# Routing, expert steps and result additions placed differently over the eight head pairs of a two-layer kernel

## The chip, the cores and the metric

The kernel runs on one core of one Trainium2 chip. The metric is device microseconds of one execution, the median of several. One profiled execution gives the page and the trace.

## What is computed

Two layers. The first adds to x (1024 tokens, 256 wide) an attention and a mixture of experts, both of the normalised x; the change touches only this layer.

```python
xn = layernorm(x)
# attention, 16 heads of 64, values of 128 (8 pairs of heads here)
z = cumlogsumexp(s);  g = exp(z shifted - z);  p = exp(s - z)
ok_t = q_t . (running sum of k, p, with decay g);   pv = softmax(ok)
o_t  = pv_t . (running sum of p, v, with decay g)
x += (rmsnorm(o) * w * silu(xn @ Wg)) @ Wo
# experts: 64, the 8 likeliest of each token
c = one_hot(top_8(softmax(xn @ gate))) * weight
x += sum over e of c[:, e] * (silu(xn @ g_e) * (xn @ u_e)) @ d_e
```

The second layer (another attention, dense units, 32 experts) follows on the sum and stays as it is.

## The kernel before

**Attention.** The 16 heads are worked on in eight pairs (0 to 7), each a `body(pair)` on every engine. A pair on PE is: transposes of kT, eT, rT for the eight tiles of 128 tokens (L742); recursion A, eight tiles of scores (L753), outputs (L797, L800) and state (L803), where DVE masks (L1481) and makes ok (L1507); the middle, with v projections, the s, k, q projections of the next pair, transposes of pv, the output product of the pair before (L717, L728; pair 0 has dummies, L837) and g projections, all L650 where they are projections; and recursion B, eight tiles (L753, L868, L871, L874), where ACT copies and squares the outputs. The last pair has its own output product behind B.

**Routing.** Logits (L634) are made ahead of the first projections. DVE takes the softmax, the top eight of each token (L1386, L1389) and `chosen`; PE counts with 72 products how many tokens chose the expert before (L676); DVE makes from it a slot in a list of 192 rows per expert, the weights, and a flag `over_p` for lists that are too long (L1397 to L1413), then the running sum and reciprocals for pair 0 (L1371, L1374). POOL scatters the token numbers to `listed` in DRAM, one indirect DMA for each of 8 tiles and 8 places (L493); SP reads them back as `list_i`, PE transposes (L884), DVE writes `idx`. In pair 0's A, DVE also picks the weights by slot, three operations of 512 a tile (slot_weights, L1468 to L1470).

**Experts.** Pairs 1 to 4 are a loop with 16 steps a pair, one for each tile of A and of B, 64 in all. A step: gathered tokens of expert s+2 are transposed (tokens_T, L692) and copied by ACT; the down product of expert s (L775); gate and up of s+1 (L703); ACT's tanh, two DVE products, a DVE copy of the result, a store by SP, the load of another expert's weights by SP, and the gathers by POOL (L477), some steps ahead.

**Combining.** Pairs 5 and 6 are a loop that gathers, for each tile of tokens and each of 8 places, the expert's result row (POOL, L535, 32 a pair) into two halves of `yg` and adds it, weighted, to `acc` (DVE, L1499): four additions behind the maximum in the middle, four behind the output product, three with each tile of B. Pair 7 has neither.

Each engine runs its own stream in the order written, and waits on semaphores; POOL and SP are in order too.

## Time and profile before

| | us |
|---|---|
| median of 3 runs | 1144.27 (1143.61 to 1150.74) |
| profiled execution, as a run | 1146.55 |
| its span, first to last instruction | 1144.8 |
| PE busy | 974.1 (85%) |
| DVE busy | 686.0 (60%) |
| POOL busy | 487.9 (43%) |
| ACT busy | 373.9 (33%) |

The page gives the busy time of each engine, the share in 40 slices, the clock that PE was granted, and the chain of work that ended last. A stretch between two times (from the span's start) can be asked for with the busy time of each engine in it. In this trace the stages of a pair are told by the first product of each kind. Pairs start with their transposes at 69.01 (pair 0), 168.94, 277.67, 384.96, ..., 682.36 (pair 6) and 763.66 (pair 7); the second layer's first statistics are at 853.04.

### The profile page before, as it was taken

Reading aid. Unit: us, or ns where it says so; the run is one execution under the profiler, and the core shown is the slowest. Engines: PE = TensorE matmul, PEld = TensorE weight load, DVE = VectorE, ACT = ScalarE, POOL = GpSimd, SP = SyncE. Lnnn points to the kernel's source line nnn. Section 1 sums busy time; section 2 is a strip of 40 time slices with the busy share of each in tenths; the row PEclk is TensorE's granted clock in tenths of the full one; section 3 lists DMA queues with packets and bytes.
Section 4 is the critical chain, followed back from the end, with each engine's and each line's share of the span. In section 5 each row is a group of like instructions: output and inputs, shape, how many; then the busy total and the mean of one; then the engine's idle time right before and its main releaser. Section 6 shows DMA issues by size and latency. Waiting matters only on the chain.

```text
span 1144.8 us, 18284 instructions
## 1 busy us (share of the span) xinstructions
PE 974.1 (85%) x5561; PEld 833.3 (73%) x5561; DVE 686.0 (60%) x1408; ACT 373.9 (33%) x1114; POOL 487.9 (43%) x471
## 2 busy tenths in 40 slices
PE   4759739899999998999899779778848779999997
PEld 4638628778978896888797658557637668887786
DVE  4397604655466447645654785675246967655687
ACT  2112313224314431443143143041315645553221
POOL 3157766214603450453037348231011276662770
PEclk8667959999999999999999999898976789999999
DMA  5000035226603650564064122110019136675441
GB/s 188 1 1 1 1 74 163 70 62 202 191 27 113 202 167 0 163 201 117 21 182 135 46 60 82 46 47 1 1 62 392 35 110 183 185 162 123 140 138 37
DMA packets 66700, 118.25 MB, mean 103 GB/s; under 512 B 12049, under 2 KB 38802, under 8 KB 66642
## 3 DMA queue, kind: packets, MB, share of 16 engines
q1 hardware_dynamic: 48754, 78.73, 21.6%
q0 software_dynamic: 17888, 38.79, 13.7%
q8 instruction: 31, 0.51, 0.2%
q14 instruction: 27, 0.22, 0.1%
HBM read 91.18 MB, written 26.30 MB: 103 GB/s over the span
## 4 chain that ended last, share of the span: by engine, by line
PE 60%; DVE 16%; issue 10%; POOL 8%; ACT 3%; DMA 2%; DVEq 1%; ACTq 0%; POOLq 0%; SPq 0%
PE bank L650 9%; PE bank L703 7%; POOL listed L493 6%; PE bank L728 5%; PE bank L775 5%; PE bank L1040 4%; PE bank L897 3%; PE bank L753 3%; PE bank L1053 3%; PE bank L797 2%; PE bank L692 2%; PE bank L717 2%; PE bank L800 2%; PE bank L868 2%; PE bank L999 2%
## 5 line engine op out<-in xcount | busy, mean ns | idle before, releaser
L477 POOL DMA_INDIRECT room<-xn_rows,stage x138 | 126.2, 914 | 268.6 <-PE bank L692 232.8
L598 POOL DMA_INDIRECT xn<-xn_rows,row_of x80 | 85.7, 1071 | 43.4 <-PE bank L1030 29.3
L703 PE MATMUL bank<-xgT,room 128*128 128x192 f32 x520 | 96.6, 329 | 0.7 <-ACT xgT L1110 0.7
L703 PEld LDWEIGHTS bank<-xgT,room 128*128 128x128 f32 x520 | 89.1, 192 | 6.0 <-issue 0.9
L535 POOL DMA_INDIRECT room<-y_rows,stage x64 | 64.4, 1006 | 63.2 <-DVE acc L1499 44.1
L493 POOL DMA_INDIRECT listed<-token_id,slot_i x64 | 66.9, 1046 | 46.6 <-DVE slot_i L1413 27.4
L1481 DVE TENSOR_TENSOR masked<-bank,causal 128x256 f32<-128x256 f32 x128 | 53.4, 420 | 54.4 <-PE bank L753 54.1
L1171 ACT ACTIVATE th<-bank 128x512 f32<-128x512 f32 x32 | 19.1, 598 | 168.1 <-PE bank L650 164.9
L1488 DVE COPY y_sb<-bank 96x512 f32<-96x512 f32 x64 | 44.0, 687 | 48.2 <-PE bank L775 48.2
L1040 PE MATMUL bank<-wres,room 128*128 x320 | 67.7, 335 | 5.6 <-ACT room L1272 5.6
L868 PE MATMUL bank<-v_sb,masked 128*128 128x128 f32 x256 | 51.0, 286 | 22.7 <-DVE masked L1481 14.9
L868 PEld LDWEIGHTS bank<-v_sb,masked 128*128 128x128 f32 x256 | 40.4, 192 | 36.2 <-DVE masked L1481 13.9
L775 PE MATMUL bank<-room,hT_s 128*96 128x256 f32 x256 | 66.3, 381 | 0.0
L1429 DVE SCALAR_TENSOR_TENSOR sil_s<-sil_s,bank 128x192 f32<-128x192 f32 x65 | 23.0, 354 | 69.8 <-ACT sil_s L1117 69.8
L608 POOL DMA_INDIRECT room<-y_rows,slot_i x48 | 49.2, 1026 | 33.0 <-DMA y_rows<-room 18.7
L728 PE MATMUL bank<-wo_sb,goT 128*128 128x256 f32 x256 | 61.3, 400 | 0.2
L1374 DVE RECIPROCAL rT<-zT 128x128 f32<-128x128 f32 x64 | 59.3, 937 | 0.0
L728 PEld LDWEIGHTS bank<-wo_sb,goT 128*128 128x128 f32 x256 | 51.1, 203 | 9.1 <-DVE goT L1443 1.2
L1040 PEld LDWEIGHTS bank<-wres,room 128*128 128x128 f32 x320 | 51.7, 195 | 6.1 <-issue 5.8
L1117 ACT ACTIVATE sil_s<-bank 128x192 f32<-128x192 f32 x65 | 21.5, 330 | 106.1 <-PE bank L703 106.1
L797 PEld LDWEIGHTS bank<-ker,masked 128*128 128x128 f32 x256 | 42.3, 200 | 16.6 <-DVE ok L1507 7.0
L797 PE MATMUL bank<-ker,masked 128*128 128x64 f32 x256 | 49.3, 281 | 4.0 <-ACT sk_sb L1128 1.8
(294 smaller groups left out, 2588.4 us busy)
## 6 DMA issues: line engine op xcount, KB each, us to landing
room<-in_w SPq DMA_DIRECT2D x68, 384.0 KB, 3.8
y_rows<-y_sb SPq DMA_DIRECT2D x64, 192.0 KB
wres<-in_w SPq DMA_DIRECT2D x4, 2560.0 KB, 20.8
y_rows<-room SPq DMA_DIRECT2D x80, 128.0 KB, 2.7
wvg_sb<-in_wvg SPq DMA_DIRECT2D x8, 512.0 KB, 5.8
wqks_sb<-in_wqks SPq DMA_DIRECT2D x8, 384.0 KB, 5.6
wst<-in_wsw SPq DMA_DIRECT2D x8, 384.0 KB, 3.2
room<-xn_rows,stage POOLq DMA_INDIRECT x138, 3.1
```

What stands on the lines that cost most here:

```text
L477: g.indirect_dma_start(xg[0:HC, slot, h, :], None, xn_rows, bass.IndirectOffsetOnAxis(ap=stage[0:HC, col + h:col + h + 1], axis=0)).then_i ...
L493: g.indirect_dma_start(listed, bass.IndirectOffsetOnAxis(ap=slot_i[:, c, k:k + 1], axis=0), token_id[:, c:c + 1], None).then_inc(s_scat, 16)
L535: g.indirect_dma_start(yg[:, q % 2, k, :], None, y_rows, bass.IndirectOffsetOnAxis(ap=stage[:, 8 * q + k:8 * q + k + 1], axis=0)).then_inc ...
L598: g.indirect_dma_start(bx[:, n % RX, :], None, xn_rows1, bass.IndirectOffsetOnAxis(ap=row_of[:, n:n + 1], axis=0)).then_inc(s_bx[n % RX], 16)
L650: last = mm(o, lhs, rhs, start=i == 0, stop=i == len(terms) - 1)
L703: last = mm(GU[:, gu * CAP:(gu + 1) * CAP], wex[:, slot, w:w + P], xgT[:, par, k, :], start=k == 0, stop=k == KD - 1)
L728: last = mm(G[n % 2][:, c * D:(c + 1) * D], oT[:, h, t:t + P], wo_sb[:, h, :], start=h == 0, stop=h == 1)
L775: last = mm(YB[0:HC, h * D:(h + 1) * D], hT_s[:, par, h * HC:(h + 1) * HC], wex[:, s % RING, 4 * P:4 * P + D], start=True, stop=True)
L797: last = mm(o, masked[:, c % 2, h * P:(h + 1) * P], ker[:, c, 1, h * 64:(h + 1) * 64], start=True, stop=c == 0)
L868: last = mm(o, masked[:, c % 2, h * P:(h + 1) * P], v_sb[:, c, h * P:(h + 1) * P], start=True, stop=c == 0)
L1040: last = mm(o, bxT[:, n % 2, k, :], w[:, :, k, :], start=k == 0, stop=k == KD - 1)
L1374: V.reciprocal(rT[:, c * P:(c + 1) * P], zT[:, c * P:(c + 1) * P]).then_inc(s_rT, 1)
```

## The change

All of it is in the first layer.

- Routing is spread: logits stand behind the fourth of six projections; the running sum and two reciprocals come before them on DVE; the choice of experts (`choose(c)`) is cut into eight steps, one behind each tile of pair 0's A. Ranks come from two products of 512 columns, over counts that DVE has summed over tiles, behind tile 5. The product with the flag stands behind A.
- The lists: no scatter. For each tile of tokens DVE marks the row and POOL the column of each place (768 and 8 x 128 elements), and PE multiplies the marks, eight products a tile in pair 0's B, and so sums the token numbers into the list in PSUM (`fill_lists`). DVE copies it to `idx`. The zeroing of `listed`, its reading back and the copies to `stage` go.
- Expert steps are spread over five pairs, 1 to 5, 66 places with none at tiles 0, 3 and 6 of A (0 and 3 in pair 5). The first steps and the last are partial; no weights or tokens beyond expert 63 are loaded.
- slot_weights moves from pair 0's A to pair 1's A.
- Results are added in pairs 6 and 7, with the same places in the pair as before.
- All loops over pairs are written out.

```diff
-STEPS = 16
-EXPERT_PAIRS = E0 // STEPS
 EP = E0 + 4
-IDX = 2 * (E0 + 6)
+FIRST_EXPERT_PAIR, FIRST_COMBINE_PAIR = 1, 6
+
+
+def expert_steps():
+
+    places = [(p, s) for p in range(FIRST_EXPERT_PAIR, FIRST_COMBINE_PAIR) for s in range(2 * TT)
+              if s not in ((0, 3) if p == FIRST_COMBINE_PAIR - 1 else (0, 3, 6))]
+    assert len(places) == E0 + 2
+    return {place: i for i, place in enumerate(places)}
+
+
+STEP_AT = expert_steps()
...
+            def mark_columns(c):
+                if c >= 2:
+                    pool.wait_ge(s_list0, c - 1)
+                for k in range(TOP0):
+                    last = g.tensor_scalar(col_hot0[:, c % 2, k, :], upto128[:], col_at[:, c, k:k + 1], token_f[:, c:c + 1],
+                                           ALU.is_equal, ALU.mult)
+                last.then_inc(s_colhot, 1)
...
+                if t >= 2 and k % 4 == 0:
+                    pool.wait_ge(s_cadd, TOP0 * (t - 2) + k + 5)
...
                     pool.wait_ge(s_slot, 1)
                     for c in range(TT):
+                        mark_columns(c)
+                    scale_wo(pair)
+                    pool.wait_ge(s_idx, 1)
+                    pool.wait_ge(s_xnd, 16)
+                    for n in range(RING - 1):
+                        gather_tokens(n)
+                    return
+                for s in range(2 * TT):
+                    i = pair.step(s)
+                    if i is not None and i + RING - 1 < E0:
+                        gather_tokens(i + RING - 1)
+                    if pair.combine and s == 0:
                         for k in range(TOP0):
-                            g.indirect_dma_start(listed, bass.IndirectOffsetOnAxis(ap=slot_i[:, c, k:k + 1], axis=0),
-                                                 token_id[:, c:c + 1], None).then_inc(s_scat, 16)
...
-            logits(0, xnT0, gate0_sb, E0)
-
             pe.wait_ge(s_wl, 1)
+            pe.wait_ge(s_xh, 4)
             pe.wait_ge(s_xl, 4)
             for n in range(PRO):
+                if n == 4:
+                    logits(0, xnT0, gate0_sb, E0)
                 if n >= 4:
                     pe.wait_ge(s_gA, n - 3)
                 elif n >= 2:
                     pe.wait_ge(s_gD, n - 1)
                 project_sqk(n // 2, n % 2, G[n % 2])
 
-            pe.wait_ge(s_chosen, 1)
-            for c in range(TT):
-                for b in range(c + 1):
-                    last = mm(bank[7][:, c * E0:(c + 1) * E0], before_t[:] if b == c else ones[:, 0:P],
-                              chosen[:, b, :], start=b == 0, stop=b == c)
-            last.then_inc(s_rank, 1)
-
-            pe.wait_ge(s_flag, 1)
-            mm(bank[6][0:1, 0:1], over_p[:, 0:1], ones[:, 0:1], start=True, stop=True).then_inc(s_flag, 1)
-            pe.wait_ge(s_sh, 1)
...
+            def rank_in_lists():
+                pe.wait_ge(s_chosen, 1)
+                mm(bank[7][:], before_t[:], picked, start=True, stop=False)
+                mm(bank[7][:], ones[:, 0:P], ranks[1][:, 3:3 + TT, :], start=False, stop=True).then_inc(s_rank, 1)
+
+            def fill_lists(c):
+                pe.wait_ge(s_rowhot, c + 1)
+                pe.wait_ge(s_colhot, c + 1)
+                for k in range(TOP0):
+                    last = mm(GU[0:HC, 0:P], row_hot0[:, c % 2, k, :], col_hot0[:, c % 2, k, :],
+                              start=c == 0 and k == 0, stop=c == TT - 1 and k == TOP0 - 1)
+                last.then_inc(s_list0, 1)
...
+                    if i is not None and i >= 2:
+                        down_s(i - 2)
+                    if i is not None and 1 <= i <= E0:
+                        gate_up_s(i - 1)
...
+                    if pair.first and c == 5:
+                        rank_in_lists()
+
+
+                if pair.first:
+                    pe.wait_ge(s_flag, 1)
+                    mm(bank[6][0:1, 0:1], over_p[:, 0:1], ones[:, 0:1], start=True, stop=True).then_inc(s_flag, 1)
...
+                    if pair.first:
+                        if c == 0:
+                            pe.wait_ge(s_flagi, 1)
+                        fill_lists(c)
...
-            pe.wait_ge(s_listf, 1)
-            tr(YB[0:HC, 0:P], list_f[:], ident[:]).then_inc(s_lT, 1)
-            tokens_T(0, 32, 0, None)
-            gate_up_s(0, 16, 0, 1, None)
-            tokens_T(1, 32, 1, 1)
-            pe.wait_ge(s_idx, 1)
-            pair_bodies(pe, body)
...
+            dve.wait_ge(s_e, 1)
+            running_sum()
+            for c in range(2):
+                reciprocal_z(c)
+            dve.wait_ge(s_lg, 1)
+            lg = bank[3][:].rearrange("p (c e) -> p c e", c=TT)
+            link(V.tensor_reduce(rmax[:], lg, AX, ALU.max))
+            V.tensor_tensor(left[:], lg, wide(rmax[:], E0), ALU.subtract).then_inc(s_sh, 1)
             for hf in range(2):
...
+            def choose(c):
+                rank = bank[7][:].rearrange("p (c e) -> p c e", c=TT)
+                if c == 0:
+                    dve.wait_ge(s_ex, 1)
+                    link(V.tensor_reduce(rsum[:], prob[:], AX, ALU.add))
+                    link(V.reciprocal(rsum[:], rsum[:]))
+                    link(V.tensor_tensor(prob[:], prob[:], wide(rsum[:], E0), ALU.mult))
+                elif c == 1:
+                    for t in range(TT):
+                        last = V.max(top[:, t, :], prob[:, t, :])
+                    link(last)
+                elif c == 2:
+                    for t in range(TT):
+                        last = V.match_replace(left[:, t, :], top[:, t, :], prob[:, t, :], -1.0)
+                    link(last)
+                    link(V.tensor_scalar(picked, left[:], 0.0, None, ALU.is_lt))
+                elif c == 3:
+                    link(V.tensor_tensor(ranks[1][:, 4:12, :], picked, ranks[0][:, 3:11, :], ALU.add))
+                    link(V.tensor_tensor(ranks[2][:, 4:12, :], ranks[1][:, 4:12, :], ranks[1][:, 2:10, :], ALU.add))
+                    V.tensor_tensor(ranks[1][:, 4:12, :], ranks[2][:, 4:12, :], ranks[2][:, 0:8, :], ALU.add
+                                    ).then_inc(s_chosen, 1)
+                elif c == 4:
+                    link(V.tensor_tensor(comb0[:], prob[:], picked, ALU.mult))
+                elif c == 6:
+                    dve.wait_ge(s_rank, 1)
+                    link(V.tensor_scalar(fits[:], rank, float(CAP), None, ALU.is_lt))
+                    link(V.tensor_tensor(prob[:], comb0[:], fits[:], ALU.mult))
+                    link(V.tensor_tensor(over0[:], comb0[:], prob[:], ALU.subtract))
+                    link(V.tensor_tensor(left[:], rank, slot_of[:].unsqueeze(1).broadcast_to([P, TT, E0]), ALU.add))
+                elif c == 7:
+                    link(V.tensor_tensor(comb0[:], picked, fits[:], ALU.mult))
+                    link(V.tensor_tensor(left[:], left[:], comb0[:], ALU.mult))
+                    for t in range(TT):
+                        last = V.max(top[:, t, :], left[:, t, :])
+                    link(last)
+                    link(V.tensor_scalar(w8[:], top[:], 0.0, JUNK + 1.0, ALU.is_equal, ALU.mult))
+                    link(V.scalar_tensor_tensor(w8[:], top[:], -1.0, w8[:], ALU.add, ALU.add))
+                    V.tensor_copy(row_i[:], w8[:])
+                    link(V.tensor_scalar(col_at[:], w8[:], 1.0 / HC, -47.5 / HC, ALU.mult, ALU.add))
+                    link(V.tensor_scalar(col_at[:], col_at[:], 12582912.0, None, ALU.add))
+                    link(V.tensor_scalar(col_at[:], col_at[:], -12582912.0, None, ALU.add))
+                    V.scalar_tensor_tensor(row_at0[:], col_at[:], -float(HC), w8[:], ALU.mult, ALU.add).then_inc(s_slot, 1)
+                    link(V.tensor_tensor(comb0[:], picked, comb0[:], ALU.subtract))
+                    V.tensor_reduce(over_p[:], comb0[:].rearrange("p c e -> p (c e)"), AX, ALU.max).then_inc(s_flag, 1)
+
+            def mark_rows(c):
+                if c >= 2:
+                    dve.wait_ge(s_list0, c - 1)
+                V.tensor_tensor(row_hot0[:, c % 2, :, :], upto128[:, 0:HC].unsqueeze(1).broadcast_to([P, TOP0, HC]),
+                                wide(row_at0[:, c, :], HC), ALU.is_equal).then_inc(s_rowhot, 1)
...
+                    expert_back(c)
                     if pair.first:
+                        choose(c)
+                    if pair.off == 1:
+                        if c == 0:
+                            link(V.tensor_copy(fits[:], prob[:]))
                         slot_weights(c, 1)
...
                 if pair.first:
+                    dve.wait_ge(s_flag, 2)
+                    V.tensor_scalar(over_i[0:1, 0:1], bank[6][0:1, 0:1], 0.5, None, ALU.is_gt).then_inc(s_flagi, 1)
+                    for c in range(2):
+                        mark_rows(c)
...
+                    if pair.first and c < TT - 2:
+                        mark_rows(c + 2)
+                if pair.first:
+                    dve.wait_ge(s_list0, TT)
+                    V.tensor_copy(idx[0:HC, 0:P], GU[0:HC, 0:P]).then_inc(s_idx, 1)
```

On PE, between the projections and pair 0 (before: gate_sb is the logits' weight, L676 the ranks, L742 the first transposes), the program before has:

```order
L634 MATMUL bank<-gate_sb,v_sb 128x64 x16
L650 MATMUL bank<-xT_hi,wqks_lo 128x512 x2
...
L650 MATMUL bank<-xT_hi,wqks_hi 128x512 x2
L676 MATMUL bank<-chosen,before_t 128x64
L676 MATMUL bank<-chosen,ones 128x64
...
L681 MATMUL bank<-ones,over_p 1x1
L742 MATMUL bank<-ident,kT 128x128
```

and the program after:

```order
L631 MATMUL bank<-xT_hi,wqks_hi 128x512 x2
L615 MATMUL bank<-gate_sb,v_sb 128x64 x16
L631 MATMUL bank<-xT_hi,wqks_lo 128x512 x2
...
L730 MATMUL bank<-ident,kT 128x128
...
L657 MATMUL bank<-room,before_t 128x512
L658 MATMUL bank<-room,ones 128x512
L741 MATMUL bank<-qbd,kT 128x256
...
L786 MATMUL bank<-sk_sb,qbd 128x64
L798 MATMUL bank<-ones,over_p 1x1
L631 MATMUL bank<-wvg_hi,xT_lo 128x256 x2
```

The ranks and the flag have moved from ahead of the transposes to tile 5 of A and to the end of A. On PE in a tile of pair 0's B (eTb and pbd are the scores' inputs) the program after has:

```order
L741 MATMUL bank<-pbd,eTb 128x256
L857 MATMUL bank<-v_sb,masked 128x128
L860 MATMUL bank<-sv_sb,pbd 128x128
L857 MATMUL bank<-v_sb,masked 128x128
L860 MATMUL bank<-sv_sb,pbd 128x128
L863 MATMUL bank<-v_sb,ker 128x256
L664 MATMUL bank<-col_hot,row_hot 96x128 x8
```

The last row is new. On POOL, behind the copy of eT for pair 0, the program before has the scatters, and the one after the marks:

```order
L467 COPY eTb<-eT 128x1024
L493 DMA listed<-token_id,slot_i 20480x1 x64
L472 TENSOR_TENSOR wo_sb<-wo_raw,gnw_sb 128x512
L547 COPY stage<-idx 128x32
L477 DMA room<-xn_rows,stage 96x256 x10
```

```order
L472 COPY eTb<-eT 128x1024
L493 TENSOR_SCALAR col_hot<-upto,col_at,token_f 128x128 x64
L477 TENSOR_TENSOR wo_sb<-wo_raw,gnw_sb 128x512
L485 DMA room<-xn_rows,idx 96x256 x6
L472 COPY eTb<-eT 128x1024
```

Sixty-four indirect DMAs have given way to as many two-operation instructions in SBUF.

## Rows read from the trace of the kernel before

**Rows 1.** Stretches: start:end, length, busy (count) of PE, PEld, DVE, ACT, POOL; PEclk, DMA, GB/s.
```profile
34.64:69.01 34.37, 15.81 (x75) 15.55 (x75) 18.62 (x55) 0.83 (x1) 6.76 (x4) 0.56 0.00 1
74.87:95.82 20.95, 18.87 (x92) 15.93 (x91) 18.74 (x36) 2.33 (x8) 16.18 (x16) 0.69 0.03 2
83.00:95.00 12.00, 11.55 (x48) 10.24 (x48) 11.40 (x23) 1.06 (x4) 9.26 (x10) 0.50 0.02 0
95.82:125.62 29.80, 26.78 (x127) 21.62 (x126) 18.69 (x31) 7.22 (x11) 23.29 (x22) 0.87 0.02 1
125.62:145.60 19.98, 15.24 (x91) 11.71 (x89) 10.84 (x18) 8.72 (x43) 15.10 (x17) 1.00 0.02 1
145.60:168.94 23.34, 4.68 (x17) 4.04 (x18) 0.53 (x3) 1.71 (x7) 13.71 (x16) 0.55 0.33 80
168.94:277.67 108.73, 103.48 (x626) 90.88 (x625) 60.89 (x112) 37.29 (x108) 43.00 (x44) 0.97 0.40 115
281.84:314.21 32.37, 32.19 (x221) 29.78 (x219) 16.03 (x41) 10.35 (x26) 20.85 (x18) 1.00 0.70 210
314.21:350.11 35.90, 32.37 (x166) 26.65 (x165) 23.18 (x30) 7.56 (x12) 0.93 (x2) 0.95 0.08 23
350.11:384.96 34.85, 33.79 (x219) 30.81 (x218) 20.98 (x40) 15.76 (x63) 15.70 (x18) 1.00 0.55 158
660.40:682.36 21.96, 15.14 (x91) 11.74 (x90) 19.02 (x35) 8.72 (x43) 10.03 (x11) 1.00 0.25 71
682.36:763.66 81.30, 66.94 (x370) 53.48 (x369) 55.37 (x98) 23.71 (x76) 41.89 (x38) 0.95 0.21 61
768.57:782.77 14.20, 13.55 (x93) 10.73 (x91) 5.79 (x18) 3.48 (x10) 5.24 (x2) 1.00 0.00 0
782.77:811.54 28.77, 24.92 (x130) 20.99 (x130) 16.80 (x22) 5.10 (x8) 1.04 (x1) 0.88 0.01 1
811.54:853.04 41.50, 27.05 (x139) 21.34 (x137) 12.53 (x23) 10.24 (x49) 2.90 (x1) 0.88 0.00 0
```

**Rows 2.** Timeline before pair 0: start, length, engine, line, what, idle time before.
```profile
38.16 1.11 DVE L1386 MAX8 top<-prob 128x8 f32<-128x64 f32 x8
...
41.47 0.69 PE L676 MATMUL bank<-chosen,before_t 128*128 128x64 f32 x2 [6.86 <-DVE chosen L1391]
...
63.01 0.69 DVE L1406 TENSOR_REDUCE over_p<-comb 128x1 f32<-128x512 f32 x1
...
67.80 6.63 DVE L1374 RECIPROCAL rT<-zT 128x128 f32<-128x128 f32 x8
...
69.01 0.45 PE L742 MATMUL bank<-ident,kT 128*128 128x128 f32 x1 [5.07 <-DVE rT L1374]
```

**Rows 3.** Timeline, POOL and PE between pair 0 and pair 1.
```profile
161.12 0.92 POOL L477 DMA_INDIRECT room<-xn_rows,stage  x1 [0.31 <-issue]
...
164.05 0.90 PE L692 MATMUL bank<-ident,room 96*128 96x96 f32 x4 [5.39 <-DMA room<-xn_rows,stage]
```

**Rows 4.** Groups by line and shape, POOL then DVE: busy us, mean ns; idle before.
```profile
L455 POOL TENSOR_TENSOR wvg_lo<-wvg_sb,wvg_hi 128x1024 fp32r<-128x1024 f32 x8 | 19.0, 2369 | 33.2 <-ACT wvg_hi L1100 19.2 <-ACT wvg_hi L1145 13.8
...
L435 POOL TENSOR_SCALAR_AFFINE_SELECT ident<-ident 128x128 f32<-128x128 f32 x1 | 0.3, 282 | 0.0
...
L1499 DVE SCALAR_TENSOR_TENSOR acc<-room,w,acc 128x256 f32 x64 | 32.9, 514 | 7.3 <-DVE acc L1499 1.7 <-DVE zT L1371 0.5
...
L1518 DVE TENSOR_TENSOR ok<-ok,mx 128x1024 f32<-128x1024 f32 x8 | 11.2, 1403 | 0.3
...
L1706 DVE TENSOR_TENSOR h_room<-upto,stats 128x768 fp32r<-128x768 f32 x8 | 7.6, 954 | 0.0
```

**Rows 5.** Timeline, PE with six list products in the second layer.
```profile
897.12 0.86 PE L962 MATMUL bank<-h_room 128*128 128x80 f32 x6 [1.44 <-DVE h_room L1709]
```

**Rows 6.** Timeline in pair 5, POOL and DVE meeting in SBUF.
```profile
618.90 1.82 POOL L455 TENSOR_TENSOR wqks_lo<-wqks_sb,wqks_hi 128x768 fp32r<-128x768 f32 x1
...
619.17 2.65 DVE L1518 TENSOR_TENSOR ok<-ok,mx 128x1024 f32<-128x1024 f32 x1
```

420 lines of the change are left out of this document (155 added, 265 removed).

## The prediction

> **What bounds the kernel now.** I read the page's busy shares first (PE 85%, DVE 60%, POOL 43%), which say that PE is the engine to follow, then the chain that ended last, whose costliest stranger is POOL's scatter at L493, and then cut the span into stretches at the first product of each stage [rows 1]. The reader should see two holes in PE's work and a regular pattern behind them. The first hole is 34.64 to 69.01: 34.4 us between the last projection and pair 0's first transpose. Inside it DVE chooses experts, PE makes 72 rank products of 64 columns from 41.5 on, and DVE makes the flag at 63 and slots, and only then the running sum and the reciprocals that pair 0 waits for [rows 2]. The second hole is 145.60 to 168.94: pair 0 is done, and PE waits while POOL issues the last of 64 scatters, the list comes back, is transposed, and the first tokens are gathered at 161 and land for T at 164.05 [rows 3]. From there PE is full: in an expert pair A takes 32.37 us with PE busy 32.19, B 34.85 with 33.79 [rows 1].
>
> **Where the 34 us before pair 0 go.** The six projections end at 34.64 now. In the new order the first waits for the last piece of xT_lo instead of for the logits, and the logits stand between the fourth and the fifth; I allow 1.3 us, so 36. Placing q's second half I put at two 512-wide operations, 1.4 (37.4), the six reciprocals that DVE left for after it 6 x 0.83 = 5.0 (eight took 6.63 [rows 2]), the last transposes and the first score 0.6: first score at 43.0 instead of 74.87, **-31.9**.
>
> **Pair 0's A.** Now DVE sets its pace: three 512-wide operations of 0.69 (about 0.72 apart [rows 2]) per tile for the slot weights, 20.95 us in all. In the new code choose() sits there. With 512-wide ones at 0.72 (1.1 where I put the spread operand higher), eight MAX8 at 1.11 [rows 2], eight replacements put at 1.5 and small ones at 0.25: step 0 2.1, step 1 1.15, step 2 2.15, step 3 2.15, step 4 0.7, step 5 none (PE adds two rank products of 512 columns, about 1 together), step 6 2.9, step 7 5.6 to the flag; with 0.6 for mask and ok per tile, and PE's own 1.8 as the floor (14.20/8 in pair 7 [rows 1]). The mask of tile 7 comes at 16.8 after the first score. But PE's flag product now stands between A and the v projections and waits for the end of step 7: 16.8 + 0.65 + 2.9 + 0.3 + 5.6 + 0.3 = 26.6. What queues behind that product is all of PE: v, s, k, q. So this stretch gets longer, **+5.6**, and PE is idle about 8 us in it.
>
> **Pair 0's middle.** 29.80 now. DVE adds two mark_rows of 768 elements (0.95 each [rows 4]) ahead of the dummies' releases: **+1.9**, 31.7. B starts at 43.0 + 26.6 + 31.7 = 101.3 (now 125.62).
>
> **Pair 0's B and the list.** Now 19.98 + 23.34 = 43.3. The scatters and the trip through DRAM go. PE adds eight list products per tile. Six of 80 columns took 0.86 [rows 5], of which a pitch of about 0.11 each counts, so 0.9 for eight. PE's busy 15.24/8 = 1.9 per tile plus 0.9 gives 2.9, since its waits for ACT (0.5 a tile) fall under the new products: 23.5 for eight tiles. Fill c needs POOL's eight marks for tile c, and marks c+2 start only after fill c. The trace has no such POOL operation. Below: the 128x128 one-input form, 0.28; above: an eighth of the 2.37 of 1024 elements with two inputs, 0.30, and as much again for what an instruction costs apart from its elements, 0.6 [rows 4]. I take 0.36, nearer the form of the same shape with one input. Eight are 2.9 a tile, just PE's own pace. POOL cannot work while it is kept out of SBUF: at 618.90 it ran a subtraction to 620.72, and DVE's 1024-wide operation that started at 619.17 took 2.65, where all eight of its kind take 11.2 [rows 4], so the other seven 1.22 each: it ended 1.1 us after POOL's [rows 6]. If DVE's mark_rows (0.95, two SBUF inputs) keeps POOL out as well, the period is 3.8 and B 2.9 + 6 x 3.8 + 0.9 = 26.6. I take 27.0, and the range 23.5 (marks at 0.28) to 2.9 + 6 x 5.75 + 0.9 = 38 (at 0.6). After the last fill the list is copied to idx, and two gathers issue and land some 4 us later (161.12 to 164.05 for the second alone [rows 3]), while PE makes pair 1's transposes (4.17) and a plain tile (1.8): hidden, by about a microsecond. Without that cover it costs 4 us. **-16.3**.
>
> The Trainium skill ("SBUF — State Buffer", § Who interferes with whom) says that a VectorE instruction with two SBUF inputs and a GpSimd one that reads SBUF exclude each other for the whole instruction. It speaks against marks on POOL beside marks on DVE; the trace agrees at the one place above. By the rule B is 26.6, without it 23.5.
>
> **Pairs 1 to 5.** Experts now take 16 steps in each of four pairs; in the new code 13, 13, 13, 13 and 14. In A an expert tile is 32.37/8 = 4.05, a plain one 1.78. A with five experts: 5 x 4.05 + 3 x 1.78 = 25.6, and 0.7 for masks that come late behind y copies, 26.3. Pairs 2 to 4: 4.17 + 26.3 + 35.90 + 34.85 = 101.2 each. Pair 1 also carries the slot weights on DVE: 2.16 + 2.1 of its own = 4.3 in an expert tile against PE's 4.05, 2.75 in a plain one against 1.8. DVE leads by little, and PE's clock may fall as it did from 83 us on in pair 0, at this sort of tile: half for all of 83.00 to 95.00 [rows 1]. I allow 2 us: 4.2 + 28.3 + 36.5 + 34.85 = 103.9. Pair 5: six experts in A (28.5), and B without the last two T and one gate/up (-2.0): 101.5. Sum 509.0, where 168.94 to 682.36 is 513.4: **-4.4**.
>
> **Pairs 6 and 7.** Pair 6 stays the kind of 682.36 to 763.66, 81.3; its gathers no longer wait for the weights of experts that don't exist, or for stage copies: **-0.5**. Pair 7 becomes a combining one. Each addition is 0.51 [rows 4]; four stand in front of g on DVE, which now waits for tanh there, +1.7 on 28.77; its B grows as 21.96 stands to 19.98, +2.1 on 41.50. **+3.8**.
>
> **Sum.** -31.9 + 5.6 + 1.9 - 16.3 - 4.4 - 0.5 + 3.8 = -41.8. The profiled execution has a span of 1144.8 us and took 1146.55 as a run, so 1.75 lie around the span; it would go to 1103.0 and 1104.75. The median of the three runs shown is 1144.27, 2.3 under that execution. The second layer is untouched. Against the median: 1144.27 - 41.8 = 1102.5.
>
> **Rivals.**
> - Marks and clock: POOL's marks take 0.5 to 0.6 each, PE idles between fills, its clock falls in B or in pair 1's A, where an expert tile at half clock costs twice 4.05. For: 0.50 granted from 83 us. Against: 1.00 through all of B now. B 34 to 38 and pair 1 +3: +10 to +14, about 1114.
> - Marks free: 0.28 each, no exclusion, no clock loss in pair 1, and choose()'s tail overlaps more: -3.5 - 2 - 3, about 1094.
> - Routing doesn't leave the path: pair 0 waits on DVE for choose() so long, at half clock, that only half of the first term stays: 1102.5 + 16, about 1118.
> - Slower: straight-line code. Five pairs that were loop bodies are now read once. If each new page of instructions stopped PE as long as a landing, 2.9 us [rows 3], 41.8/2.9 = 14 stops decide it; twice that gives 1144 + 41 = 1185. Against: pair 0 is straight-line now, and its stops all have a releaser by name. The Trainium skill ("Runtime: NRT & Kernel Launch", § Instruction fetch mechanics) says that reading ahead works in a straight line and that branches break it; by that the unrolling costs nothing. In the row, B of the loop body that ends at 384.96 is busy 33.79 of 34.85, so the branches cost little either.
>
> **How the numbers follow.** The forecast case 0.5, marks and clock 0.2, marks free 0.18, half of it lost 0.08, slower 0.02, other 0.02. 1102.5 is the first case. From 1088, which is the marks-free case with the 0.7 a pair and most of pair 7's 3.8 taken back as well, to 1120, above the second and third, leaves about 2 in 10 out. One per cent, 11.4 us, is what can be told from no change: faster 0.96, same 0.02, slower 0.02.
>
> **What would show it.** First score at 43, the v projections at 70, pair 0's B from 101 to 128, pair 1's first expert tokens without a wait, pair 6's first transpose near 637, the second layer's statistics at 811. It is wrong if the list products come at a period over 4 us, if PE's clock is at half in B of pair 0 or A of pair 1, or if plain tiles between expert tiles cost clearly more than 1.8.

## The result, and the profile after

| | before | after |
|---|---|---|
| median, us (4 runs each) | 1147.19 (1143.61 to 1150.74) | 1119.09 (1118.36 to 1123.44) |
| ratio | | 0.9767, 95% interval 0.9735 to 0.9798 |
| profiled execution: time, span | 1146.55, 1144.8 | 1119.16, 1117.4 |
| mean granted clock | 0.918 | 0.931 |

The change makes the kernel 2.3% faster. The forecast was 1102.5 us in a range of 1088 to 1120. The direction holds, and the time lies inside the range by 0.9 us; the size does not hold: 41.8 us were to go and the span shows 27.4. Some 14 us are missing, and the stretches of the trace find them. These answer to [rows 1], of the kernel after, in order: the first projection to the first score; pair 0's A, middle and B, and of B the last 25 us; pair 1's A and middle; pairs 2, 5, 6 and 7. Columns as there.

```profile
20.41:39.55 19.14, 17.21 (x92) 13.57 (x93) 14.59 (x17) 7.45 (x13) 5.11 (x3) 0.91 0.46 172
39.55:64.14 24.59, 15.45 (x99) 11.71 (x97) 20.18 (x72) 2.54 (x9) 1.39 (x2) 0.91 0.06 19
64.14:97.55 33.41, 28.71 (x127) 22.95 (x126) 17.76 (x29) 7.23 (x11) 12.16 (x15) 0.81 0.00 1
97.55:142.54 44.99, 27.14 (x156) 23.04 (x154) 16.39 (x23) 9.75 (x48) 40.67 (x49) 0.76 0.00 1
118.00:143.00 25.00, 15.26 (x77) 13.00 (x77) 6.71 (x11) 4.51 (x23) 24.09 (x30) 0.64 0.00 1
147.55:180.21 32.66, 25.70 (x156) 23.19 (x155) 27.69 (x50) 7.40 (x19) 23.19 (x19) 0.90 0.30 85
180.21:216.20 35.99, 32.30 (x166) 26.50 (x166) 25.54 (x34) 7.56 (x12) 0.00 (x0) 0.95 0.06 17
250.97:352.36 101.39, 95.27 (x579) 83.71 (x576) 56.94 (x103) 34.26 (x102) 33.16 (x31) 0.97 0.39 114
553.83:655.01 101.18, 94.76 (x577) 82.96 (x576) 57.73 (x105) 34.10 (x102) 22.94 (x20) 0.98 0.33 99
655.01:736.57 81.56, 67.71 (x370) 54.80 (x369) 53.95 (x92) 22.93 (x71) 45.46 (x41) 0.93 0.27 81
736.57:825.91 89.34, 68.70 (x381) 55.50 (x380) 53.36 (x100) 22.50 (x78) 39.32 (x34) 0.91 0.16 46
```

Set against the terms of the forecast (us, change against before, up to the second layer's statistics):

| term | forecast | measured | missed by |
|---|---|---|---|
| first score, 74.87 to 39.55 | -31.9 | -35.3 | -3.4 |
| pair 0's A, 20.95 to 24.59 | +5.6 | +3.6 | -2.0 |
| pair 0's middle, 29.80 to 33.41 | +1.9 | +3.6 | +1.7 |
| pair 0's B with the list, 43.32 to 44.99 | -16.3 | +1.7 | **+18.0** |
| pairs 1 to 5, 513.42 to 512.47 | -4.4 | -1.0 | +3.4 |
| pair 6, 81.30 to 81.56 | -0.5 | +0.3 | +0.8 |
| pair 7, 89.38 to 89.34 | +3.8 | 0.0 | -3.8 |
| sum | -41.8 | -27.1 | +14.7 |

One row carries the miss. In it GpSimd is busy 40.67 of 44.99 us and TensorE 27.14, with a granted clock of 0.76. In the line's own view of the marks, with durations in ns:

```profile
L493 POOL TENSOR_SCALAR col_hot<-upto,col_at,token_f x64: 782/786/1556, 62.7 to 140.3; 128x128 fp32r<-128x128 f32 x64
its engine sat idle before it (us, times) until:
  PE bank L664: 25.1, 1
  DVE row_at L1409: 24.7, 1
who waited for it (us, times):
  PE bank L664: 16.9, 6
```

A mark takes 0.786 us, where the forecast took 0.36 from [rows 4] and had 0.6 as its upper end. TensorE waited for them six times. Another line of this view matters as much, the third: GpSimd sat idle for 25.1 us in one piece, until tile 0's list products. The timeline shows where, here GpSimd's part of it:

```profile
62.75 13.55 POOL L493 TENSOR_SCALAR col_hot<-upto,col_at,token_f 128x128 fp32r<-128x128 f32 x16 [24.75 <-DVE row_at L1409]
101.42 3.10 POOL L493 TENSOR_SCALAR col_hot<-upto,col_at,token_f 128x128 fp32r<-128x128 f32 x3 [25.12 <-PE bank L664]
```

TensorE's part, with the flag's product and the list products, eight a tile, which answer to [rows 5]:

```profile
64.02 0.19 PE L798 MATMUL bank<-ones,over_p 128*1 128x1 f32 x2 [7.00 <-DVE over_p L1411]
...
100.31 1.01 PE L664 MATMUL bank<-col_hot,row_hot 128*96 128x128 f32 x8
102.78 1.00 PE L664 MATMUL bank<-col_hot,row_hot 128*96 128x128 f32 x8
108.88 0.87 PE L664 MATMUL bank<-col_hot,row_hot 128*96 128x128 f32 x8 [3.28 <-POOL col_hot L493]
115.42 1.51 PE L664 MATMUL bank<-col_hot,row_hot 128*96 128x128 f32 x8 [3.86 <-POOL col_hot L493]
121.96 0.87 PE L664 MATMUL bank<-col_hot,row_hot 128*96 128x128 f32 x8 [1.51 <-POOL col_hot L493]
...
141.23 1.51 PE L664 MATMUL bank<-col_hot,row_hot 128*96 128x128 f32 x8 [2.86 <-POOL col_hot L493]
...
149.87 0.50 PE L675 MATMUL bank<-ident,room 96*128 96x96 f32 x4
```

Tiles 0 and 1 are 2.47 us apart, and most of those from tile 2 on 6.54 (115.42 to 121.96): eight marks at 0.786 are 6.3. The two buffers were marked by 76.3, and GpSimd then had nowhere to write until tile 0's products ended, 25 us later. The same eight products take 0.87 us in some tiles and 1.51 in others. That is the clock: the granted one is 1.00 over the eight at 108.88 and at 121.96, and 0.50 over those at 115.42. From 118 to 143 us it is 0.64 on average. The last row answers to [rows 3]: the first gathered tokens are transposed without a wait, as forecast.

The view also holds two smaller places: TensorE waits 7.00 us for the flag, and in pair 1's A VectorE is busy 27.69 us against TensorE's 25.70. There it meets GpSimd, as in [rows 6]. VectorE in the timeline:

```profile
150.45 1.86 DVE L1463 TENSOR_TENSOR prob<-left,top 128x512 f32<-128x512 f32 x1
152.34 0.69 DVE L1464 TENSOR_TENSOR prob<-prob,fits 128x512 f32<-128x512 f32 x1
...
156.50 2.95 DVE L1449 TENSOR_TENSOR ss<-ss,rs 128x16 f32<-128x16 f32 x1
159.48 0.17 DVE L1450 TENSOR_TENSOR ss<-ss,rs 128x16 f32<-128x16 f32 x1
```

GpSimd over the same time:

```profile
150.71 1.05 POOL L472 COPY eTb<-eT 128x1024 f32<-128x1024 f32 x1
...
157.06 2.35 POOL L460 TENSOR_TENSOR wvg_lo<-wvg_sb,wvg_hi 128x1024 fp32r<-128x1024 f32 x1
```

A comparison that takes 0.68 us in the other seven tiles took 1.86 beside a copy. A product of 16 elements took 2.95, where the same product on the next line takes 0.17; it ended within 0.1 us of GpSimd's subtraction. It had begun 0.56 us before that subtraction, while GpSimd was still issuing a gather (156.11 to 157.03); what held it in that time these rows don't show.

### The profile page after: what moved, and what is told of

Read it like the earlier page. It is cut to its first block, busy times and chain, and to the rows that moved or that the text cites. A ratio compares the mean times of both kernels' runs of the same rounds, so it can differ in the third digit from the quotient of the medians.

```text
span 1117.4 us, 16557 instructions
## 1 busy us (share of the span) xinstructions
PE 959.9 (86%) x5540; PEld 822.4 (74%) x5540; DVE 697.8 (62%) x1421; ACT 372.0 (33%) x1111; POOL 464.5 (42%) x451
## 4 chain that ended last, share of the span: by engine, by line
PE 63%; DVE 22%; POOL 6%; issue 4%; ACT 3%; DMA 1%; DVEq 0%; POOLq 0%
PE bank L631 11%; PE bank L685 7%; PE bank L718 6%; PE bank L693 5%; PE bank L1025 4%; PE bank L741 4%; POOL col_hot L493 3%; PE bank L882 3%; PE bank L1038 3%; PE bank L783 2%; PE bank L707 2%; DVE pbd L1534 2%; DVE qbd L1341 2%; PE bank L786 2%; PE bank L857 2%
## 5 line engine op out<-in xcount | busy, mean ns | idle before, releaser
L485 POOL DMA_INDIRECT room<-xn_rows,idx x128 | 119.8, 936 | 321.3 <-PE bank L675 297.1
L500 POOL DMA_INDIRECT room<-y_rows,row_i x64 | 64.5, 1007 | 55.7 <-DVE acc L1491 36.1
L493 POOL TENSOR_SCALAR col_hot<-upto,col_at,token_f 128x128 fp32r<-128x128 f32 x64 | 53.2, 844 | 49.9 <-PE bank L664 25.1
L718 PE MATMUL bank<-wo_sb,oT 128*128 128x256 f32 x256 | 63.5, 410 | 0.2 <-issue 0.2
L718 PEld LDWEIGHTS bank<-wo_sb,oT 128*128 128x128 f32 x256 | 52.8, 210 | 9.8 <-issue 2.0
L857 PEld LDWEIGHTS bank<-v_sb,masked 128*128 128x128 f32 x256 | 43.0, 199 | 20.6 <-ACT th L1166 11.5
L1163 ACT COPY o_sb<-bank 128x256 f32<-128x256 f32 x64 | 23.8, 372 | 92.7 <-PE bank L860 78.7
L783 PEld LDWEIGHTS bank<-ker,masked 128*128 128x128 f32 x256 | 41.3, 193 | 16.3 <-DVE ok L1499 13.0
```

Source lines behind the costliest of these rows:

```text
L485: g.indirect_dma_start(xg[0:HC, n % RING, h, :], None, xn_rows, bass.IndirectOffsetOnAxis(ap=idx[0:HC, 2 * n + h:2 * n + h + 1], axis=0)). ...
L493: last = g.tensor_scalar(col_hot0[:, c % 2, k, :], upto128[:], col_at[:, c, k:k + 1], token_f[:, c:c + 1], ALU.is_equal, ALU.mult)
L500: g.indirect_dma_start(yg[:, t % 2, k, :], None, y_rows, bass.IndirectOffsetOnAxis(ap=row_i[:, t, k:k + 1], axis=0)).then_inc(s_yg[2 * (t ...
L718: last = mm(G[n % 2][:, c * D:(c + 1) * D], oT[:, h, t:t + P], wo_sb[:, h, :], start=h == 0, stop=h == 1)
L783: last = mm(o, masked[:, c % 2, h * P:(h + 1) * P], ker[:, c, 1, h * 64:(h + 1) * 64], start=True, stop=c == 0)
L857: last = mm(o, masked[:, c % 2, h * P:(h + 1) * P], v_sb[:, c, h * P:(h + 1) * P], start=True, stop=c == 0)
```

## The experiments

Each ratio is to the kernel before on the same chip. The profiled executions are compared by stretch, since whole times also move with other things: in the runs built on the changed kernel, pair 0's transposes begin between 34.2 and 36.8 us, and the stretches in which the clock falls to 0.50 lie elsewhere in each. The changed kernel itself, run a second time below, came out 3.9 us higher. "Changed" is the kernel after.

### The price of a mark

```
-  last = g.tensor_scalar(col_hot0[:, c % 2, k, :], upto128[:], col_at[:, c, k:k + 1], token_f[:, c:c + 1],
-                         ALU.is_equal, ALU.mult)
+  last = g.tensor_scalar(col_hot0[:, c % 2, k, :], upto128[:], col_at[:, c, k:k + 1], None,
+                         ALU.is_equal)
```

> A GpSimd column mark takes 0.786 us, is 128x128, and does two operations (equal to the column number, times the token's number). Here it does only the first, so the list holds counts instead of token numbers and the gathers fetch other rows: as many, of the same size. If the price of a mark sets pair 0's second eight steps (44.99 us), they shorten by 48 marks (six tiles that wait for a buffer) times the fall of the price: with a mark of 0.28 us by 24 us, to 21, with one of 0.6 us by 9 us, to 36, and the time falls by as much. If a second operation costs GpSimd nothing, a mark stays at 0.78 us and the time stays within 1 us. Rival: TensorE's low clock in these steps (0.50 in parts) or the list products set them; then the steps stay at 43 to 45 us although the marks get shorter.

Measured: 1115.04 us (1112.03 to 1117.81), ratio to before 0.9727 (0.9686 to 0.9768). The marks in the view of their line:

```profile
L493 POOL TENSOR_SCALAR col_hot<-upto,col_at x64: 597/603/1380, 65.6 to 135.1; 128x128 fp32r<-128x128 f32 x64
```

The stretch of B:

```profile
99.78:136.55 36.77, 23.48 (x155) 19.82 (x154) 16.16 (x23) 9.71 (x48) 32.90 (x49) 0.91 0.00 1
```

This kernel leaves out the factor, so its lists are wrong, but it does as many gathers of the same size. The second operation, with its operand, is 0.183 us of a mark's 0.786. 48 x 0.183 = 8.8 us were due, and B fell by 8.2: the price of the marks sets B. The clock rose with it (0.76 to 0.91) and TensorE's busy time fell from 27.14 to 23.48 us, so the low clock followed the waits; it did not set B. The median is only 4.0 us below the changed kernel's, less than half of what was expected of the whole time; in the profiled execution B began 2.2 us later (99.78 for 97.55) and the span fell by 7.1.

### More buffers at the same price

```
-  col_hot0 = sb("col_hot0", 2, TOP0, P, dt=F32R, stack=marks0)
+  col_hot0 = [col_oT[:, 0], col_oT[:, 1], col_oT[:, 2], col_xn[:, 0], col_xn[:, 1], col_xg[:, 0], col_xg[:, 1]]
...
-                if c >= 2:
-                    pool.wait_ge(s_list0, c - 1)
+                if c >= 7:
+                    pool.wait_ge(s_list0, c - 6)
```

The seven lie in room that oT, the expert outputs, xn and the gathered tokens otherwise use. From tile 3 on the marks also wait, once, until xn is stored and the flag is made.

> The marks keep their price (64 x 0.786 = 50.3 us), but the column marks get seven buffers instead of two, so GpSimd no longer stands idle from 76.3 to 101.4 us. Price and buffers theory: GpSimd marks from 62.7 to about 113 to 116 us without a stop, the list products of tiles 0 to 6 find their marks made, and pair 0's second eight steps fall from 44.99 to 26 to 29 us, near the 27.0 of the prediction; the middle (33.41) grows by 0 to 3 us, since VectorE's two-input operations there now run beside the marks. Time down by 14 to 18 us. Rival contention: each VectorE operation of the middle waits for a mark, the middle grows by 5 or more and the gain is under 10 us. Rival clock or list products: the second eight steps stay above 38 us and the gain is under 6 us.

Measured: 1102.99 us (1095.36 to 1107.98), ratio 0.9592 (0.9530 to 0.9653). The stretch of B:

```profile
102.07:126.96 24.89, 20.08 (x155) 17.96 (x154) 16.65 (x24) 9.65 (x48) 24.45 (x28) 0.96 0.01 2
```

TensorE's list products in the timeline:

```profile
104.83 1.00 PE L673 MATMUL bank<-col_oT,row_hot 128*96 128x128 f32 x8
107.31 1.00 PE L673 MATMUL bank<-col_oT,row_hot 128*96 128x128 f32 x8
...
119.68 1.01 PE L673 MATMUL bank<-col_xg,row_hot 128*96 128x128 f32 x8
125.66 1.51 PE L673 MATMUL bank<-col_oT,row_hot 128*96 128x128 f32 x8 [3.58 <-POOL col_oT L502]
```

B fell by 20.1 us, to 24.89, a microsecond below the expectation. Its natural pace is 2.47 us a tile; only the last tile, the one whose buffer is used twice, still waits. The middle did not grow (32.04), although GpSimd marked all through it. The marks now run from 68.6 to 125.5 us without a stop, 57 us for 64. That is the new floor: at this price the list cannot be complete earlier than 57 us after the routing.

The expectation had 64 x 0.786 = 50.3 us. The rest is what the marks pay beside VectorE. Those of two of the buffers in the view of their line:

```profile
L502 POOL TENSOR_SCALAR col_xn<-upto,col_at,token_f x16: 787/798/2407, 88.4 to 103.2; 128x128 fp32r<-128x128 f32 x16
```

The longest, 2.41 us from 95.34, lies beside a VectorE running sum of 2.32 us (94.82 to 97.14); nine more took 1.14 to 2.29, most of them beside the 0.95 us row marks.

The whole time fell by 16.1 us in the medians, with a wide spread, and the profiled span by 11.1 only. In that execution pair 0's A took 27.92 us (24.59 in the changed kernel) at a granted clock of 0.76 for 0.91, and pair 1's A 34.50 (32.66) at 0.80 for 0.90, which took back 5.2 us. Why the clock fell there, this trace does not show.

### The flag's product behind the projections

```
-                if pair.first:
-                    pe.wait_ge(s_flag, 1)
-                    mm(bank[6][0:1, 0:1], over_p[:, 0:1], ones[:, 0:1], start=True, stop=True).then_inc(s_flag, 1)
                 pe.wait_ge(s_wl, pair.at(2, 2))
...
                             project_sqk(i, hf, G[n % 2])
+                if pair.first:
+                    pe.wait_ge(s_flag, 1)
+                    mm(bank[6][0:1, 0:1], over_p[:, 0:1], ones[:, 0:1], start=True, stop=True).then_inc(s_flag, 1)
                 pe.wait_ge(s_pv, pair.at(1, 1))
```

> The one product of TensorE that sums the overflow flag stands behind the v, s, k and q projections instead of ahead of them in pair 0. TensorE waits 7.00 us for it now. Theory: the wait sits on the path, since VectorE then idles 7.72 us ahead of the clip that follows the s projection; first steps and middle of pair 0 together (24.59 + 33.41 = 58.0 us) fall by 5 to 7.5 us, and the time by 4 to 7. Rival: the second eight steps wait for GpSimd's marks of tiles 2 on, which begin only when the first list products end, so they shift with the start and nothing is given back: that also predicts the full gain. Rival no gain: VectorE's chain behind the choice (choice, maximum, subtraction, then exponential on ScalarE) ends last in any case, and the time stays within 1 us.

Measured: 1112.43 us (1107.75 to 1118.22), ratio 0.9705 (0.9650 to 0.9760). Pair 0's A and middle:

```profile
41.03:58.30 17.27, 15.13 (x96) 11.56 (x95) 13.27 (x49) 2.52 (x9) 0.00 (x0) 1.00 0.07 27
58.30:90.03 31.73, 25.67 (x129) 19.70 (x128) 24.40 (x52) 7.35 (x11) 13.59 (x16) 0.89 0.00 1
```

Together 49.0 us instead of 58.0, 1.5 more than the top of the expectation; the clock rose as well, in A from 0.91 to 1.00 and in the middle from 0.81 to 0.89. B stayed at 45.09. One product of one column, in the wrong place of TensorE's queue, cost 9 us in these two stretches; the whole time fell by 6.7 in the medians.

### The slot weights out of pair 1's A

```
-                    if pair.off == 1:
-                        if c == 0:
-                            link(V.tensor_copy(fits[:], prob[:]))
-                        slot_weights(c, 1)
...
+                if pair.first:
+                    link(V.tensor_copy(fits[:], prob[:]))
+                    slot_weights(0, 3)
+                elif pair.off <= 5:
+                    slot_weights(pair.off + 2, 1)
```

> The eight weight steps of VectorE (three operations, 2.06 us busy each) leave the first eight steps of pair 1: three go to pair 0's middle, ahead of the clip, where VectorE idles 7.72 us, and one each to that place of pairs 1 to 5, where it idles 3.67 us. Theory: pair 1's first eight steps fall from 32.66 to 25 to 27 us (pair 2's take 25.27), the middles of pairs 0 to 5 grow by 0 to 0.5 us each, and the time falls by 5 to 7 us. Rival: the middles grow by what is put in (2.06 us each, 16 in all), and the time rises by up to 9 us. Rival: pair 1's first steps are long by the clock (0.54 and 0.50 in two stretches) and keep over 30 us.

Measured: 1105.66 us (1104.42 to 1110.67), ratio 0.9634 (0.9595 to 0.9672). Pair 1's A:

```profile
149.78:172.03 22.25, 21.62 (x156) 20.13 (x155) 9.85 (x28) 7.40 (x19) 18.96 (x17) 1.00 0.41 116
```

A fell by 10.4 us, with the clock at 1.00 all through and TensorE's busy time down from 25.70 to 21.62. The middles of pairs 0 to 5 took 32.87, 35.99, 37.09, 35.88, 37.03 and 36.16 us; before the edit 33.41, 35.99, 37.10, 35.87, 37.01 and 36.16. The weights are free there. I had expected 25 to 27 from pair 2's A, but pair 1 has only its experts' first steps in A, so it could be shorter; the expectation was set by the wrong neighbour. The time was expected to fall by 5 to 7 us; it fell by 8.5 in the profiled spans and by 13.4 in the medians.

### Writing out the loops alone

```
-            with eng.Fori(0, EXPERT_PAIRS) as j:
-                body(Pair(j, 1, experts=True))
+            for j in range(EXPERT_PAIRS):
+                body(Pair(j, 1, experts=True))
```

This is the kernel before, with the same edit to every loop over pairs on every engine.

> The kernel before with nothing changed but that its loops over four pairs with experts and two pairs with results are written out on every engine; order, marks, scatters and waits stay. Theory of the prediction: writing out is worth next to nothing by itself, since the loop turns cost each engine only its branch, where it waits for others anyway: 0 to 4 us faster, so within 0.4%. Rival: the longer program is fetched late and the engines stall at it; the time rises by 10 us or more. Rival: a good part of the 27 us came from writing out; the time falls by 8 us or more.

Measured: 1138.50 us (1136.96 to 1142.48, 9 runs) beside 1149.40 for the kernel before, ratio 0.9909 (0.9880 to 0.9938). It is worth 0.6 to 1.2%, more than the 0.4% expected and against the instruction-fetch rival. By the medians (10.9 us) it meets the mark of the other rival, 8 us or more, that a good part of the gain is the writing out. Between the two traces pairs 0 to 6 are 5.7 us shorter, of which pair 5, where the expert loop ends and the one that adds results begins, has 4.5 (83.28 to 78.80), and pair 0's B 2.2; pairs 2 to 4 moved by at most 0.4. The two profiled spans differ by 4.1 us (1144.8 to 1140.7); where the rest lies, these two traces don't show. So between 4 and 11 of the change's 27 to 28 us may be the writing out and not the new places; no run of the changed kernel with its loops kept separates the two.

### The three edits together, in two forms

The first takes the seven buffers, the flag and the weights as above. The second has no weights in pair 0 and spreads all eight over pairs 1 to 5:

```
+                if 1 <= pair.off <= 5:
+                    first = (0, 0, 1, 3, 5, 7, 8)[pair.off]
+                    slot_weights(first, (0, 0, 1, 3, 5, 7, 8)[pair.off + 1] - first)
```

This gives 1, 2, 2, 2 and 1 weights to pairs 1 to 5, where the expectation below tells of two each in pairs 1 to 3 and one each in 4 and 5.

> The changed kernel with seven buffers for the column marks, the flag's product behind the projections, and the slot weights moved (three to pair 0's middle, one to each of pairs 1 to 5). If the gains of the three runs add: pair 0's second eight steps 25 us (-20), its first steps and middle 49 us (-9), pair 1's first steps 22 us (-10.4). But the flag's edit takes away the 7.7 us of VectorE's idleness that hid three weights in pair 0's middle, so up to 6.6 us come back there: sum -33 to -39 us, time 1080 to 1086. Rival: the marks of GpSimd now run beside a VectorE that has no idle time in the middle, each of its two-input operations waits for a mark in progress, the middle of pair 0 grows by over 8 us and the time stays above 1092.

> As the run with all three edits, but no weights in pair 0: two each in the middles of pairs 1 to 3, one each in those of pairs 4 and 5, where VectorE idles 3.67 us ahead of the clip and one weight takes 2.06 us. Pair 0's middle stays at 32 to 34 us; the middles of pairs 1 to 3 grow by 0.5 to 1.5 us each. Sum against the changed kernel -34 to -38 us, time 1081 to 1085, 2 to 4 us below the run with three weights in pair 0. Rival: two weights of 4.1 us fit nowhere ahead of the clip and push the exponential of ScalarE behind it; the middles grow by 3 us each and this is the slower of the two.

Measured: 1086.65 us (1084.25 to 1088.69), ratio 0.9457 (0.9399 to 0.9514), and 1088.13 us (1084.39 to 1092.66), ratio 0.9480 (0.9416 to 0.9544). Neither form is the better, and both lie above what was expected (1080 to 1086, and 1081 to 1085). Pair 0's middle and B in the first:

```profile
58.30:99.85 41.55, 28.47 (x128) 21.74 (x128) 31.44 (x62) 7.33 (x11) 35.61 (x39) 0.75 0.00 1
99.85:124.21 24.36, 19.76 (x156) 17.67 (x154) 16.28 (x23) 9.62 (x48) 24.22 (x27) 0.99 0.01 2
```

and in the second:

```profile
61.09:94.25 33.16, 27.15 (x128) 20.85 (x128) 24.56 (x52) 7.34 (x11) 27.21 (x30) 0.85 0.00 1
94.25:125.43 31.18, 21.31 (x156) 18.73 (x154) 16.28 (x23) 9.62 (x48) 30.73 (x36) 0.89 0.00 1
```

The first lost 9.8 us in the middle (31.73 with the flag alone), the second 6.3 in B. The first has three weights (6.2 us of VectorE) in that middle; B of the second waits for marks. From pair 0's first transpose to its end both took within 0.1 us of 88.6, because in both GpSimd marks without a stop until 123 or 124 us. The second's list products show it from the sixth tile on:

```profile
106.90 1.01 PE L673 MATMUL bank<-col_xn,row_hot 128*96 128x128 f32 x8
111.39 0.87 PE L673 MATMUL bank<-col_xg,row_hot 128*96 128x128 f32 x8 [1.67 <-POOL col_xg L502]
117.93 1.01 PE L673 MATMUL bank<-col_xg,row_hot 128*96 128x128 f32 x8 [3.86 <-POOL col_xg L502]
124.12 1.52 PE L673 MATMUL bank<-col_oT,row_hot 128*96 128x128 f32 x8 [3.37 <-POOL col_oT L502]
```

Buffers hide a slow producer only as long as its work fits before the deadline; taking time out elsewhere moved the deadline ahead, and the wait was back. What had to go was GpSimd's 57 us.

### The columns marked by VectorE and ScalarE

GpSimd marks nothing. VectorE compares a whole tile at once, ScalarE applies the factor, two buffers:

```
+                V.tensor_tensor(col_hot0[:, c % 2, :, :], upto128[:].unsqueeze(1).broadcast_to([P, TOP0, P]),
+                                wide(col_at[:, c, :], P), ALU.is_equal).then_inc(s_tail, 1)
...
+                A(col_hot0[:, c % 2, :, :], col_hot0[:, c % 2, :, :], ACT.Copy, scale=token_f[:, c:c + 1]).then_inc(s_colhot, 1)
```

> The column marks leave GpSimd, with two buffers as in the changed kernel: VectorE compares one tile in one operation of 1024 columns (its row marks of 768 columns are one operation as well), ScalarE multiplies it by the token's number. From 954 ns for 768 columns, 1024 take about 1.3 us. Theory that GpSimd's 6.3 us a tile set the second eight steps: they fall from 44.99 to 26 to 31 us, while the middle grows by two compares and two products, 1 to 4 us; time down by 11 to 17 us. Rival: VectorE, with masks, sums and both marks, becomes the bound, and the steps stay over 36 us.

Measured: 1099.81 us (1098.79 to 1105.57), ratio 0.9588 (0.9526 to 0.9650). Who makes the marks:

```profile
L1425 DVE TENSOR_TENSOR col_hot<-upto,col_at x8: 1210/1212/1221, 87.9 to 122.1; 128x1024 fp32r<-128x1024 f32 x8
L1102 ACT ACTIVATE col_hot<-col_hot,token_f x8: 1148/1150/1180, 89.2 to 123.4; 128x1024 fp32r<-128x1024 f32 x8
```

The stretch of B:

```profile
101.78:125.41 23.63, 20.18 (x156) 17.31 (x154) 21.98 (x29) 16.00 (x52) 0.00 (x0) 1.00 0.01 2
```

One comparison of 1.21 us and one product of 1.15 do a tile that costs GpSimd 6.3. B takes 23.63 us with only two buffers, 21.4 less than in the changed kernel and below the 26 to 31 expected; the middle takes 36.13, 2.7 more. The median is 19.3 us below the changed kernel's, where 11 to 17 were expected.

### The best version

The marks of the last run, the flag's product and the weights (1, 2, 2, 2, 1, as above) together; beside it one in which GpSimd still marks tiles 0 and 1 in pair 0's middle, by the condition below; and the changed kernel again on the same chip.

```
+                if c >= 2:
+                    V.tensor_tensor(col_hot0[:, c % 2, :, :], upto128[:].unsqueeze(1).broadcast_to([P, TOP0, P]),
+                                    wide(col_at[:, c, :], P), ALU.is_equal).then_inc(s_tail, 1)
```

> The changed kernel once more, unaltered, as the measure for the two runs beside it. Its parts should come out as before to within what the clock and the first 34 us make of them: pair 0's second eight steps 45.0 us, its first ones 24.6 to 26, pair 1's first ones 32 to 35, pairs 2 to 4 at 99 to 102; time 1114 to 1121.

> Column marks on VectorE and ScalarE with two buffers, the flag's product behind the projections, the weights two each in pairs 1 to 3 and one each in pairs 4 and 5. Parts: pair 0's first steps 17.3 us, its middle 33 to 36 (31.7 with the flag alone, and two compares of 1.2 us and two products more), its second steps 23.6 to 24.5 and not 31 as with seven buffers, since nothing waits for GpSimd there; pair 1's first steps 22.3. Against the changed kernel: pair 0 from 108.4 to 79 to 83, pair 1 from 108.4 to 98.4, time 1078 to 1083. Rival: with VectorE at 22 of 23.6 us busy in the second steps and no idle time in the middle, the compares lengthen the middle by more than they save, and the time is at or above the 1086.7 us of the three edits together.

> As the run beside it, but tiles 0 and 1 are marked by GpSimd, as in the changed kernel, during pair 0's middle, and only tiles 2 to 7 by VectorE and ScalarE. VectorE's middle is 2.4 us shorter, in exchange for its two-input operations waiting for a mark in progress (0.8 us at most each, over 13 us). Theory: pair 0's middle 31 to 33.5 us, second steps as there, time 0 to 3 us below it. Rival: the waits for the marks take back more than 2.4 us, and it is the slower one by 1 to 4 us.

Measured: the changed kernel 1122.98 us (1119.60 to 1123.97), ratio 0.9784 (0.9735 to 0.9833), above the 1114 to 1121 expected, its parts within 0.1 us of the first time in pair 0. All on VectorE: 1078.81 (1075.28 to 1081.49), ratio 0.9410 (0.9358 to 0.9462). Two tiles on GpSimd: 1077.30 (1075.84 to 1079.74), ratio 0.9392 (0.9344 to 0.9439). Pair 0's A, middle and B and pair 1's A of the first of the two:

```profile
40.95:58.22 17.27, 15.13 (x97) 11.56 (x95) 13.28 (x49) 2.34 (x8) 0.00 (x0) 1.00 0.07 30
58.22:93.07 34.85, 26.45 (x128) 20.34 (x128) 26.79 (x54) 9.63 (x13) 3.09 (x1) 0.85 0.03 8
93.07:116.70 23.63, 20.17 (x155) 17.31 (x154) 21.98 (x29) 15.97 (x52) 0.00 (x0) 1.00 0.01 2
120.97:143.22 22.25, 21.62 (x156) 20.13 (x155) 10.18 (x28) 7.40 (x19) 18.67 (x18) 1.00 0.40 117
```

Every part landed where the single runs put it, and here the gains add: no list product waits for GpSimd any more. These four stretches, 98.0 us for 135.6 in the changed kernel beside it, are 37.6 of the 46.4 us between the two profiled spans. Leaving two tiles to GpSimd shortens the middle by 1.7 us (33.12), too little for the times to tell apart. Both are about 6% faster than the kernel before, and by the medians 44.2 and 45.7 us faster than the changed one.

## Why the forecast missed

**The time inside the range.** It is no success of the working. Pair 0's B missed by 18.0 us, where the range had given that term 11 (27.0 to 38), and the total stayed below 1120 because the other terms missed by 3.3 us the other way. Among them is one that the sum did not have: writing out the loops was put at nothing, and on the kernel before it gave 4.1 us by the spans and 10.9 by the medians. The rival nearest in number, 1118 for routing that stays on the path, is not what happened: the first score came 35.3 us earlier, not half of 31.9. Of the three signs of being wrong, two came: list products at a period of 6.54 us instead of at most 4, and a clock of 0.50 over whole tiles of pair 0's B. The third did not: pair 2's A, with three plain tiles, took 25.27 for 26.3.

**First score (-31.9, measured -35.3), pair 0's A (+5.6, +3.6).** Right in kind and in most of the size: choose() now lies beside pair 0's own products and VectorE sets A's pace. The wait for the flag was forecast at about 8 us and is 7.00. What the forecast priced as part of A's length, and did not see as something to be had back, was worth 9 us by the run that moved it. Where the 3.4 and 2.0 us lie by which the two terms missed was not looked into.

**Pair 0's middle (+1.9, +3.6).** The two row marks, 0.95 us each, are the forecast part. What the other 1.7 us are is not shown; the clock was 0.81 there against 0.87 before.

**Pair 0's B (-16.3, +1.7): the step that failed.** It is the term "The trace has no such POOL operation ... I take 0.36, nearer the form of the same shape with one input. Eight are 2.9 a tile, just PE's own pace." A mark takes 0.786 us, above the 0.6 of the upper bound too. Both bounds came from other forms: the affine select of 0.28 us reads no per-partition operand and does no second operation. One operation with one such operand still cost 0.603; whether the operand, the comparison or the output's type makes the rest, no run separates. The formula around the price held in kind: 2.9 + 6 x 6.3 + 0.9 = 41.6 for 44.99 measured, and the fall of 8.2 for 8.8 due when the price was changed. The whole 0.95 us a tile that the forecast added for marks kept out by VectorE's row marks was too much: the period is 6.54 where eight marks are 6.3. With the marks off the path B took 24.89 and 23.63, so even the 27.0 of the forecast was no optimistic figure; I had put the pace at 2.9 a tile and it is 2.47. The rival "marks and clock" named the mechanism, with marks of 0.5 to 0.6 and B 34 to 38, still 7 short.

The forecast saw that the marks of tile c + 2 wait for fill c, and it did not see that GpSimd would therefore stand idle for 25.1 us before B. That is where a remedy lay without a cheaper mark, as the seven buffers showed.

The Trainium skill ("GPSIMD Engine Reference", § 4.1 Engine selection) calls GpSimd roughly at line rate for one-input elementwise work and advises VectorE for it all the same. The trace agrees with the advice and not with the rate for this form: one mark of 128 columns takes 0.786 us on GpSimd, while a VectorE product of 128x128 takes 0.28 to 0.29 (L1499); eight marks take 6.3 us on GpSimd, and 1.21 us as one comparison on VectorE plus 1.15 on ScalarE.

**Pairs 1 to 5 (-4.4, -1.0).** Pairs 2 to 4 (101.39, 100.16, 101.31 for 101.2) and pair 5 (101.18 for 101.5) are as forecast. Pair 1 took 108.43 for 103.9: A 32.66 for 28.3. The step "DVE leads by little ... I allow 2 us" was mis-sized. Without the weights A takes 22.25, so they cost 10.4 us. Seven of the eight lie in A, 14.4 us of VectorE; to these come the collisions above, 4.0 us, and a clock of 0.90 instead of 1.00. Their shares are not separated. The collisions are not needed for it: with the marks on VectorE and ScalarE the same A took 34.59 us at a clock of 0.80, and there no such comparison took over 0.75 us and the small product took 0.18.

**Pair 6 (-0.5, +0.3), pair 7 (+3.8, 0.0).** The additions in pair 7 cost nothing that the stretch shows: it took 89.34 us where 89.38 stood before, with the clock at 0.91 for 0.89. VectorE's 32 additions of about 0.49 us fit where it waited for TensorE. (In the forecast, pair 7's B was to grow by 2.1 "as 21.96 stands to 19.98"; that difference is 2.0.)

**The rival of instruction fetch.** Nothing speaks for it. Written out, the kernel before is 0.6 to 1.2% faster. Some of the 27 us may be this, where the sum had nothing; how much stays open.
